# Source attention of a two-layer graph network: one group matrix for four tiles, x1 and its square added in one operation, last query chunk behind the group maximum, key product last on VectorE

**Trace summary.** The page is one execution under the profiler, slowest core; times in us unless marked ns, Lnnn a source line. Parts: engine busy times, 40 slices in busy tenths (PEclk is TensorE's granted clock), DMA queues, the critical chain, the costliest instruction groups (busy, mean ns, idle before and its releaser), DMA issues. The chain is left out here.

```text
span 1765.0 us, 25176 instructions
## 1 busy us (share of the span) xinstructions
PE 1582.9 (90%) x6863; PEld 1062.5 (60%) x6863; DVE 1139.1 (65%) x2836; ACT 872.2 (49%) x2283; POOL 1012.7 (57%) x904
## 2 busy tenths in 40 slices
PE   5999999999989579999899999499869999997987
PEld 4778877888868445555455555366447777773222
DVE  4556556652212159899899999445536666665987
ACT  2332223211111147788788888457644444443776
POOL 0027778777777567777777777236622222224980
PEclk9999999999999789999999999689989999997998
DMA  4455445545544288977888888259943333332998
GB/s 133 121 149 139 111 109 152 146 112 131 127 109 123 81 230 254 253 223 215 238 255 247 251 255 234 66 155 309 353 157 110 115 114 115 115 116 81 311 295 262
DMA packets 151167, 312.00 MB, mean 177 GB/s; under 512 B 41822, under 2 KB 44358, under 8 KB 151020
## 3 DMA queue, kind: packets, MB, share of 16 engines
q1 hardware_dynamic: 78044, 152.32, 28.7%
q0 software_dynamic: 61824, 137.59, 28.3%
q10 hardware_dynamic: 11160, 20.48, 3.8%
HBM read 214.81 MB, written 103.03 MB: 180 GB/s over the span
## 5 line engine op out<-in xcount | busy, mean ns | idle before, releaser
L1100 ACT COPY a_kv<-a_k_p 125x512 f32<-125x512 f32 x80 | 46.9, 586 | 392.3 <-PE a_k_p L256 392.3
L1886 POOL DMA_INDIRECT v_total<-group_sums,d_sum_row x80 | 86.2, 1077 | 219.5 <-PE v_turned_p L1934 201.2
L1334 DVE TENSOR_TENSOR a_lo<-a_turned_p,a_hi 128x500 fp32r<-128x500 f32 x80 | 54.2, 678 | 206.5 <-ACT a_hi L1105 206.4
L926 POOL DMA_INDIRECT nodes_without_edges<-node_i,a_empty_at x80 | 98.0, 1225 | 142.1 <-issue 142.1
L1476 PE MATMUL b_q_p<-s_wq_whole,b_whole 128*126 128x512 f32 x320 | 152.3, 597 | 0.0
L254 PE MATMUL a_k_p<-a_wk_hi,a_hi 128*125 128x512 f32 x320 | 131.3, 410 | 10.0 <-issue 8.1
L254 PE MATMUL a_v_p<-a_wv_hi,a_hi 128*125 128x512 f32 x320 | 136.7, 427 | 0.0
L254 PE MATMUL v_conv_p<-n_w_hi,v_hi 128*125 128x512 f32 x320 | 132.1, 413 | 2.0 <-DVE y L1988 1.5
L256 PE MATMUL a_k_p<-a_wk_hi,a_lo 128*125 128x512 f32 x320 | 128.5, 402 | 0.0
L255 PE MATMUL a_k_p<-a_wk_lo,a_hi 128*125 128x512 f32 x320 | 128.3, 401 | 0.0
L255 PE MATMUL a_v_p<-a_wv_lo,a_hi 128*125 128x512 f32 x320 | 127.0, 397 | 0.0
(11 more groups left out here) (388 smaller groups left out, 4414.0 us busy)
## 6 DMA issues: line engine op xcount, KB each, us to landing
key_value_rows<-a_kv SPq DMA_DIRECT2D x80, 448.0 KB
group_sums<-s_cut SPq DMA_DIRECT2D x80, 252.0 KB
a_xn<-in_x SPq DMA_DIRECT2D x80, 224.0 KB
v_x<-x_rows SPq DMA_DIRECT2D x80, 224.0 KB
f_x<-x_rows SPq DMA_DIRECT2D x80, 224.0 KB
out<-y ACTq DMA_DIRECT2D x40, 448.0 KB
a_keys<-in_src SPq DMA_DIRECT2D x16, 312.5 KB, 4.1
a_keys<-in_dst SPq DMA_DIRECT2D x16, 312.5 KB, 4.1
```

The lines of the kernel that those rows point to most:

```text
L926: g.indirect_dma_start(filler_d, bass.IndirectOffsetOnAxis(empty_at[:, t:t + 1].bitcast(U32), 0), c.node_i[:, t:t + 1], None, bounds_check ...
L1886: g.indirect_dma_start(total[p][:, :], None, sums_d, bass.IndirectOffsetOnAxis(s.sum_row[:, x.num:x.num + 1], 0), bounds_check=T * SLOTS - ...
```

**Timings so far.**

| | before |
|---|---|
| median of 3 runs | 1787.83 us |
| the profiled execution, its own time | 1766.76 us |
| its span | 1765.0 us |
| key products (L1650), first and last start | 631.1 and 1110.4 us |
| PE busy in 919 to 1015 us | 89.28 of 96 us |
| DVE busy in 919 to 1015 us | 89.99 of 96 us |
| ACT busy in 919 to 1015 us | 79.14 of 96 us |
| granted clock in 919 to 1015 us | 1.00 |

**Reference program.**

```python
q = (q * scaling).reshape(n, H, Fh)            # q, k, v = split(x @ W)
aw = jnp.einsum('ehf,ehf->eh', q[src], k[dest])
m = jax.ops.segment_max(aw, src, num_segments=n)
e = jnp.exp(aw - m[src])
denom = jax.ops.segment_sum(e, src, num_segments=n)
out = jax.ops.segment_sum((e / denom[src])[:, :, None] * v[dest], src, num_segments=n)
x1 = layernorm(x + out)
mu = jnp.mean(x1, axis=0)                      # second layer: sums of x1 and of its square
var = jnp.mean((x1 - mu) ** 2, axis=0)
```

**Change tried.** The group matrix is made for four tiles in one tensor_tensor against broadcast keys, in two buffers of four. x1 and its square lie side by side in SBUF, so that one VectorE operation of 1024 columns adds both; the square left PSUM for it. On TensorE the last of the four query chunks moves behind the group maximum (TOP). On VectorE the key product and its reduction move from the middle to the end of a step, the group matrix stands ahead of the gap, and the residual addition stands ahead of `prob`.

```diff
+        groups = ring(2, sb, "group", [SLOTS, NEXT, SLOTS])
+        x1_sq = ring(R, sb, "x1_sq", [SLOTS, 2, D])
+        x1, sq = [m[:, 0, :] for m in x1_sq], [m[:, 1, :] for m in x1_sq]
...
 tensor
                     if x := at(0):
-                        in_whole(x, range(HALVES or 2, KC)).then_inc(q_ready, 1)
+                        in_whole(x, range(HALVES or 2, KC - 1))
                     if x := at(-1):   # turn of the scanned maxima
...
                     if x := at(-2):   # acc_p, the sum over groups
...
                     if x := at(-1):
                         pe.wait_ge(run_kept, x.num + 1)
-                        pe.wait_ge(group_ready, x.num + 1)
-                        t_.matmul(small_p[x.num % 2][:, TOP], group[x.num % R][:, :], ends[x.num % 2][:, :],
+                        pe.wait_ge(group_ready, x.num // NEXT + 1)
+                        t_.matmul(small_p[x.num % 2][:, TOP], group(x), ends[x.num % 2][:, :],
                                   start=True, stop=True).then_inc(top_ready, 1)
+                    if x := at(0):
+                        in_whole(x, (KC - 1,)).then_inc(q_ready, 1)
...
 scalar
                     if x := at(-3):
                         act.wait_ge(x1_ready, x.num + 1)
-                        act.wait_ge(summed_sq, x.num)
-                        a.activation(sq_p[0:SLOTS, 0:D], x1[x.num % R][:, :], ACT.Square).then_inc(sq_ready, 1)
+                        a.activation(sq[x.num % R], x1[x.num % R], ACT.Square).then_inc(sq_ready, 1)
...
 vector, behind the scan
                     if x := at(-4):
                         dve.wait_ge(sq_ready, x.num + 1)
-                        dve.wait_ge(summed_sq, x.num)
-                        v.tensor_tensor(acc[1][:, :], acc[1][:, :], sq_p[0:SLOTS, 0:D], ALU.add).then_inc(summed_sq, 1)
                         dve.wait_ge(summed, x.num)
-                        v.tensor_tensor(acc[0][:, :], acc[0][:, :], x1[x.num % R][:, :], ALU.add).then_inc(summed, 1)
-                    if x := at(0):
-                        (key product L1650 and its reduction L1652)
+                        v.tensor_tensor(sums[:, :, :], sums[:, :, :], x1_sq[x.num % R][:, :, :], ALU.add).then_inc(summed, 1)
+                    if (x := at(0)) and x.num % NEXT == 0:
+                        k, m = x.num // NEXT, x.num // NEXT % 2
+                        dve.wait_ge(keys_in[m], 16 * (k // 2 + 1))
+                        if k >= 2:
+                            dve.wait_ge(sum_ready, NEXT * (k - 1))
+                        v.tensor_tensor(groups[m][:, :, :], keys[m][:, :, :],
+                                        s.key[:, x.num:x.num + NEXT].unsqueeze(2).to_broadcast([SLOTS, NEXT, SLOTS]),
+                                        ALU.is_equal).then_inc(group_ready, 1)
                     if x := at(-1):
                         (gap L1657)
-                    if x := at(0):
-                        v.tensor_scalar(group[x.num % R][:, :], keys[m][:, x.num % NEXT, :], column(s.key, x), None,
-                                        ALU.is_equal).then_inc(group_ready, 1)
-                    if x := at(-1):
-                        (prob L1670)
                     if x := at(-2):
                         dve.wait_ge(sum_ready, x.num + 1)
                         if not x.is_last():
                             dve.wait_ge(carried, x.num + 2)
                         dve.wait_ge(own_in[u], 16 * (x.num // O + 1))
                         v.scalar_tensor_tensor(own[u][:, :], acc_p[p][:, 0:D], column(s.end, x), own[u][:, :],
                                                ALU.mult, ALU.add, accum_out=row_sum[p][:, :]).then_inc(mixed, 1)
+                    if x := at(-1):
+                        (prob L1670)
+                    if x := at(0):
+                        (key product L1650 and its reduction L1652)
```

More of the change, by code:

```diff
@@ L1339, in _, with attend_once @@
                     pass
-def attend_once(nc, c, s, x_d, kv_d, x1_d, keys_d, filler_d, acc, w, near_keys, near_keys_d):
+def attend_once(nc, c, s, x_d, kv_d, x1_d, keys_d, filler_d, sums, w, near_keys, near_keys_d):
     with ExitStack() as own_stack:
@@ L1368, in attend_once @@
         qk, pv = ring(2, sb, "qk", [SLOTS, D]), ring(2, sb, "pv", [SLOTS, D])
-        group = ring(R, sb, "group", [SLOTS, SLOTS])
+        groups = ring(2, sb, "group", [SLOTS, NEXT, SLOTS])
         score, run = ring(2, sb, "score", [SLOTS, H]), ring(2, sb, "run", [H, SLOTS])
@@ L1372, in attend_once @@
         recip, alpha, mass = ring(2, sb, "recip", [SLOTS, H]), ring(2, sb, "alpha", [SLOTS, H]), ring(2, sb, "mass", [1, H])
-        x1 = ring(R, sb, "x1", [SLOTS, D])
+        x1_sq = ring(R, sb, "x1_sq", [SLOTS, 2, D])
+        x1, sq = [m[:, 0, :] for m in x1_sq], [m[:, 1, :] for m in x1_sq]
         spare = sb("spare", [SLOTS, D], BF16)
@@ L1376, in attend_once @@
             "row_sum", "less_mean", "spread", "logv", "rstd", "shift"))
-        turned_p, q_p, sq_p = (pb(m, [128, 512]) for m in ("turned_p", "q_p", "sq_p"))
+        turned_p, q_p = (pb(m, [128, 512]) for m in ("turned_p", "q_p"))
         acc_p, small_p = ring(2, pb, "acc_p", [SLOTS, 512]), ring(2, pb, "small_p", [SLOTS, 512])
@@ L1387, in attend_once @@
             exp_ready, prob_ready, mass_ready, mass_kept, recip_ready, alpha_ready, carried, pv_ready, sum_ready, \
-            mixed, mean_ready, spread_ready, log_ready, rstd_ready, shift_ready, x1_ready, sq_ready, summed, \
-            summed_sq = (sem(m) for m in (
+            mixed, mean_ready, spread_ready, log_ready, rstd_ready, shift_ready, x1_ready, sq_ready, \
+            summed = (sem(m) for m in (
                 "cleared", "turned_ready", "hi_ready", "lo_ready", "q_ready", "prod_ready", "score_ready",
@@ L1393, in attend_once @@
                 "recip_ready", "alpha_ready", "carried", "pv_ready", "sum_ready", "mixed", "mean_ready",
-                "spread_ready", "log_ready", "rstd_ready", "shift_ready", "x1_ready", "sq_ready", "summed",
-                "summed_sq"))
+                "spread_ready", "log_ready", "rstd_ready", "shift_ready", "x1_ready", "sq_ready", "summed"))
         AHEAD, BEHIND = 5, 6
@@ L1400, in column, with group @@
             return table[:, x.num:x.num + 1]
+        def group(x):
+            return groups[x.num // NEXT % 2][:, x.num % NEXT, :]
         def index(table, x):
@@ L1450, in body @@
                         if k >= 2:
-                            sp.wait_ge(group_ready, NEXT * (k - 1))
+                            sp.wait_ge(group_ready, k - 1)
                         sp.dma_start(keys[m][:, :, :], keys_d[x.num:x.num + NEXT, :].rearrange("(a t) e -> a t e", a=1)
@@ L1506, in body @@
                             pe.wait_ge(mixed, x.num - 1)
-                        t_.matmul(acc_p[p][:, 0:D], group[x.num % R][:, :], pv[p][:, :], start=True, stop=True) \
+                        t_.matmul(acc_p[p][:, 0:D], group(x), pv[p][:, :], start=True, stop=True) \
                             .then_inc(sum_ready, 1)
@@ L1524, in body @@
                         pe.wait_ge(prob_ready, x.num + 1)
-                        t_.matmul(small_p[x.num % 2][:, MASS], group[x.num % R][:, :], prob[x.num % 2][:, :],
+                        t_.matmul(small_p[x.num % 2][:, MASS], group(x), prob[x.num % 2][:, :],
                                   start=True, stop=True).then_inc(mass_ready, 1)
@@ L1597, in _ @@
                     v.memset(own[u][:, :], 0.0)
-                for m in acc:
-                    v.memset(m[:, :], 0.0)
+                v.memset(sums[:, :, :], 0.0)
                 v.memset(w.bias_row[:, :], 0.0).then_inc(w.cleared, 1)
@@ L1679, in body @@
                                                ALU.mult, ALU.add, accum_out=row_sum[p][:, :]).then_inc(mixed, 1)
+                    if x := at(-1):
+                        p = x.num % 2
+                        dve.wait_ge(exp_ready, x.num + 1)
+                        dve.wait_ge(mass_kept, x.num)
+                        v.tensor_tensor(prob[p][0:1, :], prob[p][0:1, :], mass[1 - p][:, :], ALU.mult) \
+                            .then_inc(prob_ready, 1)
+                    if x := at(0):
+                        p, u = x.num % 2, x.num % V
+                        dve.wait_ge(q_ready, x.num + 1)
+                        dve.wait_ge(kv_in[u], 16 * (x.num // V + 1))
+                        v.tensor_tensor(qk[p][:, :], q_p[0:SLOTS, 0:D], kv[u][:, 0:D], ALU.mult).then_inc(prod_ready, 1)
+                        dve.wait_ge(prod_ready, x.num + 1)
+                        v.tensor_reduce(score[p][:, :], heads(qk[p][:, :]), op=ALU.add, axis=AX.X).then_inc(score_ready, 1)
                 unrolled(body, AHEAD, BEHIND, 2)
@@ L2234, in resnorm_gnn_pair @@
         c = lasting_constants(nc, ctx)
-        acc = [ctx.enter_context(nc.sbuf_tensor(f"column_sums{j}", [SLOTS, D], F32)) for j in range(2)]
+        sums = ctx.enter_context(nc.sbuf_tensor("column_sums", [SLOTS, 2, D], F32))
```

(3 more changed lines are left out.)

**Effect.** The edit cost 2.9% of the run time.

The changed kernel took 1834.53 us (median of 4 runs, 1826.57 to 1843.28) against 1782.36 us for the kernel before (median of 4): ratio 1.0292, 95% interval 1.0206 to 1.0378. It is slower. The profiled execution took 1826.57 us, its span is 1824.8 us.

The account below looks back on a forecast made before the run. VectorE set the pace at 5.95 us a step; the new order closes a VectorE-ScalarE loop of 4.54 + 0.04 + 0.78 + 1.31 = 6.67 us, 0.72 more, 58 us over 80 steps: 1787.8 + 58, about 1846 us, range 1818 to 1864.

Parts of the forecast that it names:

- The loop and its size: Reciprocal, ScalarE, carry copy, residual addition, prob, product and reduction close a loop over both engines: 6.67 us a step, 0.72 above 5.95.
- which the forecast had named as possible: On ScalarE, the square written to SBUF may cost some more on the loop; no size was given.
- That ScalarE's work stands in this loop: ScalarE's stretch from reciprocal to the end of the carry copy counts in the loop: 5.02 us, 4.54 less TensorE waits.
- That the merged operations save about 0.1 us a step: On VectorE, the group matrix and the wide addition together save about 0.1 us a step, falling into new idle time.
- The rival that the forecast named: ScalarE's work overlaps, loop stays below VectorE's work; 80 x 0.33 = 26 us saved, 1762 us; faster by over 1%: 0.07.
- The total: The step grows 0.72 us; over 80 steps 58 us, giving 1787.8 + 58, about 1846 us.
- the long steps, which it had named as something that may lose less: Steps that were longer than 5.95 us before may lose less; no size was given.

**Why the prediction was right, and where it missed.**

The main cause of the loss is the new order on VectorE. The residual addition must wait for ScalarE's carry copy, ScalarE's step begins only after VectorE's reciprocal, and the key product with its reduction was put between the two. The step grew from 5.94 to 6.78 us. With the new order alone, and none of the merged operations, the kernel took 1829.5 us, 1.032 of before; the whole change is 1.029. The moves on VectorE were not run one by one; that product and reduction are what closes the loop is read from the traces, where they hold 1.31 of the 2.07 us between carry copy and reciprocal.

- **The loop and its size.** Forecast: 4.54 us from the reciprocal to the end of the carry copy, 0.04 to release VectorE, 0.78 for the residual addition and the scaling of the carried exponentials (`prob`), 1.31 for product and reduction, 6.67 together. Measured in one step of the changed kernel: 4.66 (982.55 to 987.21), 0.09, 0.76, 1.31, together 6.82; the median step is 6.78. The mechanism was right, and two terms were too small. In the first, the carry copy starts 0.64 us after the square where it was 0.58 without its wait, which the forecast had named as possible and put at nothing; the rest lies in small gaps. In the second, VectorE starts 0.09 us after the carry copy, not 0.04. With the new order and the square still in PSUM the step was 6.74 us.
- **That ScalarE's work stands in this loop.** Moving the square, 0.62 us, behind the carry copy in the changed kernel cut the median step from 6.78 to 6.25 us. It took 0.53 us out of the loop and not 0.62, because the carry copy starts 0.16 us behind the short copy ahead of it, where the square had started 0.05 us behind that copy.
- **The reordered query chunk** is not to blame: with it back in its old place the changed kernel's step was longer, 6.96 us, and the kernel took 1844.9 us.
- **That the merged operations save about 0.1 us a step.** This step of the prediction missed. With the merges alone in the old order the median step was 5.95 us, as before, because the shorter work of VectorE became a longer wait for the exponential, 0.50 us for 0.23. And the merges have a price that the forecast didn't name: GpSimd's indirect operations that begin under the wide addition take 1.67 us instead of 1.02. In steps of 5.95 us that fills GpSimd. The merges alone took 1802.1 us, 1.55% over before; in the profiled pair 16 us of it lie in the stage and 15 behind it, under a lower clock that may be no consequence. The rival that the forecast named, a kernel of 1762 us, had counted both, the 0.23 us wait and the 0.1 us, as gains; the first grew and the second did not show.
- **The total.** 58 us were forecast over 80 steps; the medians differ by 52. In the profiled pair the longer step is worth 66 us, 12 come back because the long steps of before are gone, and 6 lie behind the stage. So the forecast of the difference came near partly by luck, by two errors that offset each other: a step 0.12 us too short, and the long steps, which it had named as something that may lose less, put at nothing. Another 5 us of the 1846 forecast against 1834.5 lie in the kernel before, which took 1787.8 us when the forecast was made and 1782.4 with one run more.
- **Why the long steps went.** An estimate from the means of the stage: before, GpSimd's four operations and the 0.30 us behind each take 5.58 us a step, and one more operation in every second step of the first half adds 0.72, together 6.30 in a step of 5.94. That is too much, and the five long steps lie in that half. In the changed kernel it is 5.73 + 0.68 = 6.41 in 6.78, and no step is long. With the merges alone it is 5.93 + 0.72 in 5.95, and the long steps hold 25.7 us; with the extra operations moved ahead of the stage they hold 5.6. This would also explain why the two halves don't add up: from first to last key product the order alone cost 51 us, the merges alone 16, both together 54. It is not the only source of long steps: with the query chunk back in its old place six steps took 8.6 us at a median of 6.96, and why is open.

**What to carry to other kernels.**

Where engines run in fixed order and wait for one another, look at each operation between "released by the other engine" and "releases the other engine": work moved in there lengthens every step even on an engine that becomes less busy. Take the two halves of such a loop from rows, drop the waits that will vanish, and add; it gave the step within 0.15 us here. Before widening a VectorE operation that reads two SBUF operands, see what GpSimd issues during it and how much room its queue has, and expect a stall to appear only where the step is short enough for that queue to matter.

**What the runs showed of the hardware.**

An indirect DMA issued by GpSimd while VectorE ran an addition of two SBUF operands lasted longer by about what was left of that addition: 1.70 us with 0.74 left in one step, 1.67 us with 0.75 left on average over 75 of them, 1.02 us where VectorE ran nothing. Where VectorE's operation had one of its two operands in PSUM the delay was small or none: 1.09 us for the 60 that began under the addition of a square in PSUM, 1.01 us for the 64 that began under the key product of the changed kernel. Other VectorE operations that read SBUF twice show it too: in the kernel before, those that began under the value weighting (L1630), with 0.52 us left on average, took 1.35 us, and 14 under the 512-column addition of x1, with 0.36 us left, 1.27 us. The Trainium skill, "SBUF — State Buffer", section "SBUF: two separate sides", tells of a port pair that the two engines hold in turn for a whole instruction; these numbers fit it. Merging the additions saved 0.06 us of issue on VectorE (1.12 for 1.18).
